# The first sequence's opening in halves of 256 tokens with PSUM banks of their own, and the weight split of pairs 8 to 15 moved behind the first gate product

### What is the reference?

```python
def layernorm(x): return (x - mean(x)) / sqrt(var(x) + 1e-5)      # over the 128 features
# attention: 16 heads of 8; a query sees keys at a distance of at most 16
q, k, v = (layernorm(x) @ W + b for W, b in ((Wq, bq), (Wk, bk), (Wv, bv)))
scores = where(abs(i - j) <= 16, q @ k.T / sqrt(8), -inf)
attn   = (softmax(scores) @ v) @ Wo + bo
x1     = x + layernorm(attn)
# feed-forward: softmax over 40 experts (32 real, 8 zero), the best 6 times 2.5
x2     = layernorm(x1)
s      = softmax(x2 @ cls_w.T); idx = top_k(s + bias, 6); w = 2.5 * s[idx]
y      = x2 * sum(w of the zero experts)
for e in range(32): y += w[e] * (silu(x2 @ Wg[e].T) * (x2 @ Wu[e].T)) @ Wd[e].T    # inner size 64
out    = x1 + layernorm(y)
```

### Which lines change?

The opening of the first sequence runs by halves of 256 tokens (two tiles) with semaphores and PSUM banks of their own, down to the first gate product. In the step that follows, the eight late slots, empty of experts there, are no longer walked; what stood in them is in `opening()` or in the slots 0 to 2. The low parts of the weights of pairs 8 to 15 (pieces 8 to 11) are made by POOL from a raw copy by ACT in `probs`, and pieces 10 and 11 are transposed behind gate products 0 and 1. A quarter of the 16 DMAs that spread the values is issued by ACT. The counts of `keep_clock` change. Left out of the diff below: the declarations of semaphores, and helpers that are the same as before with `[h]` for a half.

```diff
@@ POOL: opening and its new functions
+            def own_low_second_half():
+                pool.wait_ge(q_lo_ready, 1)
+                for h in range(HPG):
+                    pool.tensor_scalar(q_in_place[:, 1, HALF:NB, h, :],
+                                       q_lo[:, half_cols(1)].rearrange("p (b q) -> p b q", q=QB),
+                                       own_head[:, h:h + 1], None, ALU.mult).then_inc(first_own_low, 1)
+            def turned_low_second(n):
+                pool.wait_ge(turned_hi, n + 1)
+                pool.tensor_tensor(turn_target(n, gu_lo, None), raw_turned(n), turn_target(n, gu_hi, None).bitcast(F32),
+                                   ALU.subtract).then_inc(second_lo, 1)
             def opening():
-                first_deviations(0)
+                first_deviations_half(0)
+                first_deviations_half(1)
                 first_deviations(1)
-                low_queries(0)
-                low_keys(0)
+                low_queries_half(0)
+                low_keys_half(0)
+                low_keys_half(1)
+                low_queries_half(1)
+                own_low_second_half()
                 output_bias()
                 low_queries(1)
                 low_keys(1)
+                attention_deviations_half(0)
+                second_deviations_half(0)
+                attention_deviations_half(1)
+                second_deviations_half(1)
+                for n in range(ROWS_FIRST, TURNS):
+                    turned_low_second(n)
@@ ACT
             def turned_high(n):
+                act.wait_ge(turned, n + 1)
+                high = act.activation(turn_target(n, gu_hi, down_t), turn_bank(n), ACT.Copy)
+                if n < ROWS_FIRST:
+                    high.then_inc(turned_hi, 1)
+                else:
+                    act.wait_ge(probs_t_ready[1], 2)
+                    act.activation(raw_turned(n), turn_bank(n), ACT.Copy).then_inc(turned_hi, 1)
             def opening():
...
                 values(0)
                 first_norm(1)
+                for c in range(SP_VALUES, 4):
+                    spread_first_values(c)
+                exponentials(0, 0)
                 take_xn(1)
...
+                take_heads_half(0)
+                turned_high(4)
+                take_heads_half(1)
+                turned_high(5)
+                values(1)
+                second_norm_half(0)
+                turned_high(6)
+                take_x2_half(0)
+                turned_high(7)
+                second_norm_half(1)
+                take_x2_half(1)
+                turned_high(8)
+                route_exp(0)
+                act.activation(table_probe[:], minus_half[:, 0:1], ACT.Silu)
+                turned_high(9)
@@ DVE
             def opening():
-                first_statistics(0)
+                first_statistics_half(0)
+                first_statistics_half(1)
                 first_statistics(1)
-                own_queries_in_place()
+                own_queries_in_place(0, 0)
+                own_queries_in_place(0, 1)
+                own_queries_in_place(1, 0)
                 shift_scores(0, 0)
                 shift_scores(0, 1)
                 turn_probs(0, 0)
                 turn_probs(0, 1)
                 shift_scores(0, 2)
                 shift_scores(0, 3)
+                divide_heads(0, 0)
                 turn_probs(0, 2)
                 turn_probs(0, 3)
-                divide_heads(0, 0)
+                attention_statistics_half(0)
+                turned_low(2)
+                turned_low(3)
+                divide_heads(0, 1)
+                add_attention_half(0)
+                attention_statistics_half(1)
+                turned_low(4)
+                add_attention_half(1)
+                turned_low(5)
+                low_x2_half(0)
+                low_x2_half(1)
+                route_shift(0)
@@ DVE, the step
+            if at == (0, 0): route_scores(b); find_top(b)      # gate_up(0) of pair 0 comes behind
+            if at == (0, 1): weigh_experts(b)
-   queries_01_second=(-5, 2), queries_23_second=(-1, 1)
+   queries_01_first=(0, 2), queries_23_first=(2, 0)
@@ PE
             def opening():
-                keep_clock(y_ps[:], 25)
-                turn_xn(0)
-                keep_clock(y_ps[:], 3)
-                queries_keys(0)
+                keep_clock(score_ps[:, 0], 14)
+                turn_xn_half(0)
+                turn_xn_half(1)
+                queries_keys_half(0)
+                queries_keys_half(1)
                 values(0)
-                keep_clock(y_ps[:], 3)
+                keep_clock(score_ps[:, 0], 4)
                 scores_in_place(0)
...
-                mix_values(0, 0)
-                pe.wait_ge(shifted_ready, 2 * (NSTAGE - 1))
-                keep_clock(score_ps[:, 0], 8)
-                pe.wait_ge(shifted_ready, 2 * NSTAGE)
                 turn_weights(2)
                 turn_weights(3)
-                keep_clock(score_ps[:, 0], 4)
+                mix_values(0, 0)
+                turn_heads_half(0)
+                project_half(0)
+                keep_clock(work_b[:], 3)
+                mix_values(0, 1)
+                turn_weights(4)
+                turn_heads_half(1)
+                project_half(1)
+                turn_weights(5)
+                values(1)
+                turn_weights(6)
+                turn_weights(7)
+                turn_x2_half(0)
+                turn_weights(8)
+                turn_weights(9)
+                pe.wait_ge(x1_var_ready, 1)
+                keep_clock(up_odd[:], 6)
+                turn_x2_half(1)
+                logits(0)
@@ PE, the step
-   keep_clock of 3 at (-8, 2), 19 at (-4, 2), 3 behind turn_x2, 5 at (0, 1)
+   turn_weights(10) at (0, 1); turn_route and turn_weights(11) at (1, 1)
@@ PE, gate_and_up
+                if n == 0:
+                    pe.wait_ge(turned_hi, ROWS_FIRST)          # 8 pieces
+                    pe.wait_ge(turned_lo, GU_TURNS // 2)
+                if n == 5:
+                    pe.wait_ge(turned_hi, TURNS)
+                if n == PAIRS // 2:
+                    pe.wait_ge(second_lo, GU_TURNS // 2)
@@ SP
             def opening():
-                load_x(0)
-                sp.dma_start(table_sb[:], table).then_inc(table_in, 16)      # now ACT's first DMA
+                load_x_first(0)
+                load_x_first(1)
...
-                for c in range(4):
+                for c in range(SP_VALUES):                     # 3
                     spread_values(0, c)
                 load_weights(sp, 1)
                 part_queries_keys(1)
+                for c in range(4):
+                    spread_values(1, c)
```

More of the change, by code:

```diff
@@ L223, in turn_piece, with turn_bank, raw_turned @@
         def turn_piece(k):
[L225 to L228, removed]
+            if k < 2:
+                return False, k
+            if k < 2 + GU_TURNS // 2:
+                return True, k - 2
+            if k < ROWS_FIRST:
+                return False, k - GU_TURNS // 2
+            return True, k - DOWN_TURNS
+        def turn_bank(k):
+            return ((gate_ps, up_even) if k < ROWS_FIRST else (work_a, work_b))[k % 2][:]
+        def raw_turned(k):
+            at = 512 * (k % 2)
+            return probs[:, 3 - (k - ROWS_FIRST) // 2, at:at + 512]
         def turn_target(k, gu, down):
@@ L286, in value_banks, with half_tiles, half_cols, turned_bank @@
         def value_banks(a):
-            return ((gate_ps[:], up_even[:]), (work_a[:], work_b[:]))[a] if a < 2 else (score_ps[:, 0], score_ps[:, 1])
+            return (work_a[:], work_b[:]) if a < 2 else (score_ps[:, 0], score_ps[:, 1])
+        def half_tiles(h):
+            return range(h * HT, (h + 1) * HT)
+        def half_cols(h):
+            return slice(h * HT * P, (h + 1) * HT * P)
+        def turned_bank(h):
+            return (score_ps[:, 0], y_ps[:])[h][:, half_cols(h)]
+        def attn_bank(h):
+            return (score_ps[:, 1], up_odd[:])[h]
+        def slots_of(late):
+            return SLOTS if late is not None else EARLY
         def score_banks(s, u):
@@ L402, in step @@
                         part_queries_keys(a)
-                    value_slots = SP_AT["values_second" if late is None else "values"]
-                    if a is not None and slot in value_slots:
-                        spread_values(a, value_slots.index(slot))
+                    if late is not None and a is not None and slot in SP_AT["values"]:
+                        spread_values(a, SP_AT["values"].index(slot))
                     if b is not None and not first(b) and slot == SP_AT["x_again"]:
@@ new lines, in low_queries_half, with low_keys_half @@
+            def low_queries_half(h):
+                cols = half_cols(h)
+                pool.wait_ge((first_q_f, q_hi_ready)[h], 1)
+                pool.tensor_tensor(q_lo[:, cols], q_f[:, cols], q_hi[:, cols],
+                                   ALU.subtract).then_inc((first_q_lo, q_lo_ready)[h], 1)
```

(55 more changed lines are left out.)

313 lines of the change are left out of this document (228 added, 85 removed).

### Where does the old version spend its time?

The page is one execution under the profiler, slowest core; times in us unless marked ns, Lnnn a source line. Parts: engine busy times, 40 slices in busy tenths (PEclk is TensorE's granted clock), DMA queues, the critical chain, the costliest instruction groups (busy, mean ns, idle before and its releaser), DMA issues.

```text
span 260.4 us, 6105 instructions
## 1 busy us (share of the span) xinstructions
PE 239.0 (92%) x2323; PEld 160.9 (62%) x2323; DVE 183.6 (71%) x482; ACT 131.8 (51%) x213; POOL 126.8 (49%) x141
## 2 busy tenths in 40 slices
PE   5999789978999999999988999999999979998990
PEld 2456558545676666566756675666675656877870
DVE  6278977789986738999976479999855753343316
ACT  2376537454773596249627774199244733233220
POOL 4341801104644784273357863623666438568552
PEclk9999999999999999999999999999999999999997
DMA  6951494115650604342567133433662016624101
GB/s 137 215 91 24 103 194 99 27 33 130 212 187 6 198 5 101 117 107 67 150 177 209 35 75 94 135 74 96 182 181 85 3 38 197 208 94 125 36 0 42
DMA packets 39023, 27.93 MB, mean 107 GB/s; under 512 B 17706, under 2 KB 30546, under 8 KB 38994
## 3 DMA queue, kind: packets, MB, share of 16 engines
q1 hardware_dynamic: 38418, 27.22, 39.5%
q0 software_dynamic: 144, 0.26, 0.6%
q10 hardware_dynamic: 432, 0.07, 0.2%
HBM read 22.72 MB, written 1.31 MB: 92 GB/s over the span
## 4 chain that ended last, share of the span: by engine, by line
PE 52%; SPq 15%; DVE 13%; ACT 5%; POOL 5%; issue 5%; DMA 3%; DVEq 0%; POOLq 0%; ACTq 0%
PE y_ps L1261 9%; SPq L338 8%; SPq L356 4%; PE y_ps L1055 3%; PE gate_ps L1215 3%; PE gate_ps L1216 3%; PE gate_ps L1217 3%; SPq L330 3%; PE score_ps L1055 3%; PE score_ps L1238 2%; DVE pair_sb L919 2%; PE y_ps L1238 2%; PE work_b L1170 2%; DMA route_wide<-route_dram 2%; PE work_a L1170 2%
## 5 line engine op out<-in xcount | busy, mean ns | idle before, releaser
L478 POOL TENSOR_TENSOR pair_sb<-pair_sb,route_wide 128x512 f32<-128x512 f32 x64 | 81.8, 1285 | 80.0 <-DMA route_wide<-route_dram 36.0
L676 ACT ACTIVATE pair_sb<-gate_ps 128x512 f32<-128x512 f32 x58 | 34.6, 596 | 62.3 <-PE gate_ps L1217 61.9
L1261 PE MATMUL y_ps<-pair_sb,down_t 128*128 128x512 f32 x96 | 50.7, 609 | 0.0
L1215 PE MATMUL gate_ps<-x_hi,gu_hi 128*128 128x512 f32 x58 | 37.7, 651 | 1.3 <-ACT pair_sb L676 0.9
L919 DVE TENSOR_TENSOR pair_sb<-pair_sb,up_even 128x512 f32<-128x512 f32 x32 | 21.9, 683 | 22.9 <-ACT pair_sb L676 13.0
L919 DVE TENSOR_TENSOR pair_sb<-pair_sb,up_odd 128x512 f32<-128x512 f32 x32 | 21.9, 684 | 22.1 <-ACT pair_sb L676 10.1
L1216 PE MATMUL gate_ps<-x_hi,gu_lo 128*128 128x512 f32 x58 | 22.9, 395 | 0.0
L1217 PE MATMUL gate_ps<-x_lo,gu_hi 128*128 128x512 f32 x58 | 22.9, 394 | 0.0
L846 DVE STREAM_TRANSPOSE probs_t<-probs 128x1024 f32<-128x1024 f32 x16 | 19.1, 1225 | 0.4 <-ACT probs L642 0.4
L1215 PEld LDWEIGHTS gate_ps<-x_hi,gu_hi 128*128 128x128 f32 x58 | 11.0, 190 | 12.3 <-issue 10.0
L835 DVE TENSOR_REDUCE row_max<-score_ps 128x8 f32<-128x512 f32 x28 | 17.9, 680 | 0.7 <-PE score_ps L1112 0.7
(11 more groups left out here) (239 smaller groups left out, 479.2 us busy)
## 6 DMA issues: line engine op xcount, KB each, us to landing
route_wide<-route_dram SPq DMA_DIRECT2D x128, 128.0 KB, 3.0
qk_parts<-qk_split SPq DMA_DIRECT2D x36, 68.0 KB, 2.1
heads_out<-in_L_attn_x SPq DMA_DIRECT2D x4, 256.0 KB, 3.3
pair_sb<-in_L_ffn_gate_up_proj SPq DMA_DIRECT2D x4, 256.0 KB, 5.4
route_wide<-in_L_ffn_gate_up_proj SPq DMA_DIRECT2D x4, 256.0 KB, 4.4
v_own<-v_rows SPq DMA_DIRECT2D x48, 18.0 KB, 1.9
x_sb<-in_L_attn_x SPq DMA_DIRECT2D x3, 256.0 KB, 3.7
out<-tail_sb SPq DMA_DIRECT2D x3, 256.0 KB, 2.4
```

Source lines behind the costliest of these rows:

```text
L478: pool.tensor_tensor(hidden[:, p % HB, :], gated[:, n % GB, :], route_wide[:, n % RING, :], ALU.mult).then_inc(hidden_ready, 1)
L676: act.activation(silu_sb[:, p % 2, :], gate_bank(e, p), ACT.Silu).then_inc(silu_ready, 1)
L1215: pe.matmul(ps, w_hi, a_hi, start=start, stop=False)
L1261: pe.matmul(y_ps[:], down_t[:, p, :], hidden[:, p % HB, :], start=(p == 0), stop=(p == PAIRS - 1)).then_inc(down_done, 1)
```

### How long did it take before?

| | before |
|---|---|
| median of 3 runs | 262.8 us |
| the profiled execution, its own time | 262.18 us |
| its span | 260.4 us |
| PE busy | 239.0 us (92%) |
| DVE busy | 183.6 us (71%) |
| ACT busy | 131.8 us (51%) |
| POOL busy | 126.8 us (49%) |
| granted TensorE clock, mean | 0.994 |

### What happened to the run time?

The kernel now needs 1.9% more time.

The changed kernel takes 267.35 us (median of 4 executions, 266.70 to 268.52) against 262.9 us before (median of 4, 262.59 to 264.42). The ratio is 1.019, with a 95% interval of 1.0139 to 1.024: slower by about 2%, where the prediction said 257.3 us.

A forecast was written before the change was run, and what follows sets the result against it. The opening was taken as a latency chain, bounded by VectorE from 14.05 us, then engine hops, with VectorE again the limit behind the gate and TensorE setting later slots. 262.8 - 3.3 - 4.5 + 2.3 = 257.3 us, range 254.5 to 261.0 us.

The forecast's parts named there:

- The lead at that product: At the first gate product: start near 44 us instead of 51.82 us, 7.8 us earlier.
- Ahead of the gate the path is VectorE and hops between engines: Opening: a latency chain; VectorE bounds it from 14.05 us, then engine hops until the first gate product at 51.82 us.
- The masked queries start at 10.8 instead of 14.05 us: Opening: 14 unread matmuls instead of 25 and half-width work start the head-masked queries earlier, 3.3 us gained.
- whose DMAs came sooner as forecast: Opening: spread values, which held the value product until 29.84 us, come sooner since ScalarE issues four of sixteen DMAs.
- Halves overlap the hops: Between softmax and gate: halves overlap the hops and the last four weight subtractions leave VectorE, 4.5 us gained.
- 2.3 us is given back behind the gate: Behind the first gate product: masked queries (1.66 us) and routing ahead of the first gate-up product (0.6 us) cost 2.3 us.
- The masked queries cost about what was said: Behind the gate: 1.66 us of masked queries, formerly done in VectorE's idle time, now fall where VectorE is the limit.
- the 0.6 us of the routing: Behind the gate: routing stands ahead of the first gate-up product and gives back 0.6 us.
- the strongest way to the other side: Unread matmuls removed, idle gaps lower TensorE's clock; eight slots at half clock add 11.5 us, about 268 us; no own chance.
- Later slots follow the earlier ones at a fixed distance: Slots after the third score shift ending at 67.7 us: set by TensorE, following the earlier ones at a fixed distance.

The follow-up runs named there:

- a second program: Changed kernel with GpSimd's copy first and half of sequence 1's masked queries put back ahead of the first gate product; 265.2 us, ratio 1.016 against the kernel before.

### Why was the prediction wrong?

The main cause of the slowdown is the order of the work in the opening: it makes TensorE wait ahead of the score products, and with that the lead is lost that was to pay for the work moved behind the first gate product. The lead at that product was to be 7.8 us and was nil (51.92 against 51.82 us), while the stretch behind it, up to the first down product, took 4.6 us more. Two places in the order do it. GpSimd was given 3.77 us of masked low queries ahead of a copy of 0.29 us, for which TensorE waited 2.88 us; in the traces this puts VectorE's second score shift (it takes each row's maximum off the scores, in four sets) 3.0 us back. And two weight pieces were put ahead of the third score product, the second of them into a bank that ScalarE had yet to release, which puts the third shift 2.2 us further back.

This is shown by two runs in which TensorE's waits were filled with unread matmuls, so that its clock stayed full. With the order as changed the kernel took 1.0106 of the time before; with the copy first and the two weight pieces behind the fourth score product 0.9937, that is 4.4 us less, and there the lead at the gate product was 6.0 us. Filling alone, with the order kept, took the ratio from 1.0190 to 1.0106. That is the lower clock's share, about 2.2 us, as a point estimate whose intervals just overlap.

- "Ahead of the gate the path is VectorE and hops between engines, with TensorE full of unread work." Right for the kernel before, and the trap: TensorE was taken as never in the way. In the changed kernel VectorE waited 4.76 and 2.30 us for it.
- "The masked queries start at 10.8 instead of 14.05 us, 3.3 us won." Right as far as it went: they started at 10.78 us and the first score shift at 15.68 instead of 18.81 us. The failed step is the silent one behind it, that the shifts then follow as before. The third shift started at 30.36 instead of 27.02 us, so a lead of 3.1 us became a delay of 3.3 us. That the copy stands behind GpSimd's new work can be seen in the diff. The value product, whose DMAs came sooner as forecast, gained nothing by it, as it now started behind the late scores.
- "Halves overlap the hops, and weight subtractions leave VectorE: 4.5 us more." Mis-sized but there: from the third shift to the gate product the kernel before took 24.8 us and the changed one 21.6 us, a gain of 3.2 us. It just made good the delay: the gate product started at 51.92 against 51.82 us, where 44 us was predicted.
- "2.3 us is given back behind the gate." Too small: from gate product to first down product it was 21.0 instead of 16.4 us, 4.6 us. The masked queries cost about what was said: from the end of VectorE's last routing product to the end of the second sequence's third score shift it was 12.9 instead of 11.7 us, although a gate-up product of 0.6 us had moved out of that stretch. The term that was too small is the 0.6 us of the routing ahead of the first gate-up product: from the gate product to the end of that routing product it was 6.7 instead of 4.1 us. In it VectorE waited 0.96 us for the SiLU of pair 0, which stood behind two copies of a weight piece on ScalarE, then did the gate-up product of 0.6 us, and its last routing product took 1.01 instead of 0.33 us beside GpSimd; the routing also began 0.4 us later after the gate product. The last 0.9 us fell behind the third shift, where the clock was low: from 69 us on a gate or up product took 0.43 us start to start instead of 0.24. With the clock full the stretch was 20.2 us, and with both groups of masked queries ahead of the gate 18.3 us. That this stretch of the trace costs its full length in time is not shown: moving the queries alone took the ratio only from 1.0106 to 1.0089.
- "If TensorE gets idle gaps, the clock falls, and eight slots at half clock cost some 11.5 us, about 268 us in all." This was named as the strongest way to the other side, and the time came out near it, at 267.35 us, by luck and not by that sum. The clock fell for two stretches only, one of some 10 us in the opening and one of some 5 us at 69 us, and its share was about 2.2 us of the loss; the order that opened the gaps cost more (4.4 us) than the clock behind them. That the lower clock comes after the idle stretch agrees with the Trainium skill, page "TensorE: Matmul & The Clock Gate", Part 1, which says that the array has a full and a half rate, chosen by how busy it has been; this case's windows show 1.00 and 0.50.
- "Later slots follow the earlier ones at a fixed distance." This was right for the changed kernel: what happens ahead of the first down product moves the end one to one. From it to the end of the span it was 192.2 us before and 192.7 us after, and 191.3 to 193.1 us in the four runs of the changed kernel whose clock was kept full. It did not hold for the kernel before with 50 unread matmuls left out, where it was 207.1 us.

### What carries over to other kernels?

When a change gives an engine new work, look at what stood behind that place in its fixed order and who waits for it: a copy of 0.29 us held TensorE for 2.88 us, and through it VectorE. Price a rearranged latency chain by the next engine in it as well as by the one that looked like the limit, and check every place from which unread matmuls are taken for the wait that they covered. Fill waits with unread work only together with the order: with one gap filled the clock fell at the next and the kernel took 1.032 of the time before, with all filled 1.0106, with the opening's order mended too 0.9937, and with the masked queries ahead of the gate as well 0.9885.

### What was not expected of the hardware?

- An operation of VectorE ended only when GpSimd's had. The last routing product, 128x160 elements, took 0.33 us in the kernel before with GpSimd idle. In the changed one it took 1.01 us, where GpSimd was subtracting a weight piece until 58.44 us, and ended at 58.63. The same 1.01 or 1.02 us stands in the traces of all seven runs of the changed kernel's variants. In the kernel before, too, it took 0.86 to 0.89 us for the three later sequences, each time beside a GpSimd product and ending 0.18 or 0.19 us behind it. So the price was the rest of GpSimd's operation, not a factor. The Trainium skill, page "GPSIMD Engine Reference", section 1, says that GpSimd's way to SBUF is shared with VectorE and that operations with two SBUF inputs contend; this one has two, and the trace agrees. GpSimd's timeline of the changed kernel, then VectorE's and GpSimd's of the kernel before, alone and beside each other:

```profile
57.17 1.27 POOL L611 TENSOR_TENSOR gu_lo<-probs,gu_hi 128x512 fp32r<-128x512 f32 x1 [0.18 <-ACT probs L685]
```

```profile
55.60 0.33 DVE L905 SCALAR_TENSOR_TENSOR r_weight<-r_marked,r_scaled 128x160 f32<-128x160 f32 x1
...
102.51 0.89 DVE L905 SCALAR_TENSOR_TENSOR r_weight<-r_marked,r_scaled 128x160 f32<-128x160 f32 x1
```

```profile
101.92 1.29 POOL L478 TENSOR_TENSOR pair_sb<-pair_sb,route_wide 128x512 f32<-128x512 f32 x1 [2.27 <-DVE pair_sb L919]
```

- The clock fell behind less than one long wait, and not each time. With GpSimd's copy put first, and no wait of over 1.2 us from the first transposes on, it was 0.66 between 20 and 25 us, behind a wait of 1.19 us and a stretch with TensorE busy 3.81 of 5 us. In a second program, the same up to 43 us, it stayed at 1.00 there, behind a wait of 1.38 us and with TensorE busy 3.62 of 5 us.
- With 50 unread matmuls fewer and nothing else changed, the kernel before had three waits of about 3 us, 8.9 us in all, from 75 us on, each ahead of the last 3 of 128 small products, in the one execution that was profiled. What held TensorE there was not found.
